# Ranks of a counting sort of graph edges: by matrix products instead of scans

## The diff under test

In the sort, the count with the comparison, the 64 scans and the sum over weighted rows are gone. For each pair of buckets, VectorE compares the keys; TensorE multiplies the 0/1 rows by a strictly upper triangular matrix (the number of edges of the same bucket and column in earlier partitions) and counts columns by products; ScalarE copies the first product out of PSUM, VectorE masks it, and TensorE adds it up in PSUM with an identity. The keys are turned by a product, stored in DRAM and read back to 128 partitions, so that 256 small products (one per column of edges, the two halves of the columns alternating) pick each edge's base. The layer-norm statistics and the fetch of the mixer's weights move into the sort. GpSimd scatters 128 columns in each of the two phases, not 136 and 120. In the projections, a block's three denominators are made between its products, and the third division comes after its values.

```diff
@@ -360,126 +362,272 @@
+        member = ph.sb("member", [P, BUCKETS, EJ], BF16)
+        owner = ph.sb("owner", [P, HALF, P], BF16)
+        number = ph.sb("number", [P, 2])
+        before = ph.sb("before", [P, 2, 2, EJ], BF16)
+        chosen = ph.sb("chosen", [P, 2, 2, EJ], BF16)
+        count = ph.sb("count", [P, BUCKETS, 2], BF16)
+        total = ph.sb("total", [P, BUCKETS], I32)
...
-            "a_done", "a_ready", "e_done", "rec_ready", "x_in", "weighed")
+        psE = ph.ps("psE", [P, 64, HEADS])
+        psP = [ph.ps(f"psP{u}", [P, 2, EJ]) for u in range(2)]
+        psS = ph.ps("psS", [P, 2, EJ])
+        psK = ph.ps("psK", [P, D])
+        psC = psK[:, 0:4 * BUCKETS].rearrange("p (b h k) -> p b h k", h=2, k=2)
...
+            for k in range(4):
+                sp.dma_start(we[k * ED:(k + 1) * ED, k * HEADS:(k + 1) * HEADS], w["We"]).then_inc(S.w_in, 16)
+            sp.wait_ge(S.keyT_ready, 1 + BASE)
+            sp.dma_start(G.key_dram.rearrange("h f p -> f h p"), keyT[:, :, :]).then_inc(S.key_out, 16)
+            sp.wait_ge(S.key_out, 16 + BASE)
+            for h in range(2):
+                sp.dma_start(owner[h * BUCKETS:(h + 1) * BUCKETS, :, :].rearrange("b f p -> b (f p)"),
+                             G.key_dram[h].rearrange("f p -> (f p)").partition_broadcast(BUCKETS)
+                             ).then_inc(S.key_in, 16)
+            sp.dma_start(G.X[:, :, :], w["x"].rearrange("(t p) d -> p t d", p=P)).then_inc(S.x_in, 16)
+            sp.wait_ge(S.blank_ready, 1 + BASE)
             for k in range(4):
                 n = NCH * REC // 4
                 sp.dma_start(G.rec_dram.rearrange("(p c) r -> p (c r)", p=P)[:, k * n:(k + 1) * n],
-                             blank[:, :]).then_inc(blanked, 16)
-            sp.dma_start(G.X[:, :, :], w["x"].rearrange("(t p) d -> p t d", p=P)).then_inc(x_in, 16)
-            sp.wait_ge(blanked, 64 + BASE)
-            sp.wait_ge(x_in, 16 + BASE)
+                             blank[:, :]).then_inc(S.blanked, 16)
+            for k, name in enumerate(("mix_wq", "mix_wk", "mix_wv")):
+                sp.dma_start(G.Q[:, :, (k + 1) * D:(k + 2) * D], w[name].rearrange("(c p) n -> p c n", p=P)
+                             ).then_inc(S.mix_in, 16)
+            sp.wait_ge(S.blanked, 64 + BASE)
+            sp.wait_ge(S.mix_in, 48 + BASE)
...
-            pool.memset(blank[:, :], -1.0).then_inc(blank_ready, 1)
-
-            pool.wait_ge(ranked, HALF + BASE)
-            pool.tensor_tensor(rank[:, 0:HALF], rank[:, 0:HALF], onehot[:, 0:HALF], ALU.mult).then_inc(weighed, 1)
-            pool.wait_ge(weighed, 1 + BASE)
-            pool.tensor_tensor(rank[:, 0:HALF // 2], rank[:, 0:HALF // 2], rank[:, HALF // 2:HALF],
...
-
-            def member(b, u):
-                dve.tensor_scalar(onehot[:, bass.ds(b, 1), :].rearrange("p a j -> p (a j)"), key[:, :],
-                                  col(G.iota512, b), 0.0, ALU.is_equal, ALU.add,
-                                  accum_out=col(bs.count, b)).then_inc(bs.counted, 1)
-            loop(dve, BUCKETS, member, 4)
-            bucket_starts_vector(dve, bs)
-
-            sl = Step(dve, slotted, 0, 12)
-            sl.did(dve.tensor_copy(G.edge_end[:, :], bs.end[:, :]))
-
-            def number(b, u):
-                hot = onehot[:, bass.ds(b, 1), :].rearrange("p a j -> p (a j)")
-                dve.tensor_tensor_scan(rank[:, bass.ds(b, 1), :].rearrange("p a j -> p (a j)"), hot, hot,
-                                       col(bs.first, b), ALU.add, ALU.bypass).then_inc(ranked, 1)
-            loop(dve, BUCKETS, number, 4)
-
-            for n in range(n_batches):
-                dve.wait_ge(e_done, 2 * n + 2 + BASE)
-                dve.tensor_tensor(rec[:, n * 64:(n + 1) * 64, 0:HEADS], psE[:, n],
-                                  be[:, :].unsqueeze(1).to_broadcast([P, 64, HEADS]), ALU.add).then_inc(rec_ready, 1)
-            dve.wait_ge(ranked, BUCKETS + BASE)
-            sl.do(dve.tensor_tensor(rank[:, HALF:], rank[:, HALF:], onehot[:, HALF:], ALU.mult))
-            sl.do(dve.tensor_reduce(slot[:, 0], rank[:, HALF:].rearrange("p b j -> p j b"), AX.X, ALU.add))
-            dve.wait_ge(weighed, 2 + BASE)
-            sl.do(dve.tensor_reduce(slot[:, 1], rank[:, 0:HALF // 2].rearrange("p b j -> p j b"), AX.X, ALU.add))
-            sl.do(dve.tensor_tensor(slot[:, 0], slot[:, 0], slot[:, 1], ALU.add))
-
-            sl.do(dve.tensor_copy(ka[:, :], slot[:, 0]))
...
+            dve.tensor_tensor(key[:, :], ka[:, :], kb[:, :], ALU.add).then_inc(S.key_ready, 1)
+            dve.wait_ge(S.key_ready, 1 + BASE)
+
+            def members(c):
+                for b in (2 * c, 2 * c + 1):
+                    dve.tensor_scalar(member[:, b], key[:, :], float(b), None, ALU.is_equal).then_inc(S.member_ready, 1)
+
+            def choose(c):
+                u = c % 2
+                dve.wait_ge(S.before_ready, c + 1 + BASE)
+                if c >= 2:
+                    dve.wait_ge(S.chosen_done, c - 1 + BASE)
+                dve.tensor_tensor(chosen[:, u], before[:, u], member[:, 2 * c:2 * c + 2], ALU.mult
+                                  ).then_inc(S.chosen_ready, 1)
+
+            def edge_bias(n):
+                dve.wait_ge(S.e_done, 2 * n + 2 + BASE)
+                dve.tensor_tensor(rec[:, n * 64:(n + 1) * 64, 0:HEADS], psE[:, :, :],
+                                  be[:, :].unsqueeze(1).to_broadcast([P, 64, HEADS]), ALU.add).then_inc(S.rec_ready, 1)
+            for c in range(AHEAD):
+                members(c)
+
+            rs = Step(dve, S.rec_step, 0, 8)
+            for c in range(PAIRS_B):
+                if c + AHEAD < PAIRS_B:
+                    members(c + AHEAD)
+                if c == 1:
+                    rs.did(dve.tensor_scalar(ka[:, :], dst[:, :], 6, 4, ALU.logical_shift_right,
+                                             ALU.logical_shift_left))
+                    rs.did(dve.tensor_scalar(kb[:, :], dst[:, :], 15, None, ALU.bitwise_and))
+                    rs.did(dve.tensor_scalar(src[:, :], src[:, :], P - 1, None, ALU.bitwise_and))
...
+                    rs.did(dve.tensor_copy(rec[:, :, 10], kb[:, :]))
+                    rs.did(dve.tensor_copy(rec[:, :, 8], src[:, :]))
+                choose(c)
+                if c in (15, 23, 31):
+                    edge_bias((c - 15) // 8)
+
+            bs = Step(dve, S.base_step, 0, 8)
+            dve.wait_ge(S.total_done, 1 + BASE)
+            bs.do(dve.tensor_scalar(total[:, :], psT, float(GROUP - 1), None, ALU.add))
+            shift = GROUP.bit_length() - 1
+            bs.do(dve.tensor_scalar(total[:, :], total[:, :], shift, shift, ALU.logical_shift_right,
+                                    ALU.logical_shift_left))
+            bs.do(dve.tensor_copy(padded[:, :], total[:, :]))
+            bs.do(dve.tensor_tensor_scan(end[:, :], padded[:, :], padded[:, :], 0.0, ALU.add, ALU.bypass))
+            bs.do(dve.tensor_tensor(first[:, :], end[:, :], padded[:, :], ALU.subtract))
+            bs.do(dve.tensor_tensor(first[:, :], first[:, :], mask[:, :], ALU.mult))
+            bs.do(dve.tensor_reduce(first_of[:, :], first[:, :], AX.X, ALU.add))
+            dve.wait_ge(S.base_done, 1 + BASE)
+            bs.do(dve.tensor_scalar(base[:, 0], psF, first_of[:, 0:1], None, ALU.add))
+            sl = Step(dve, S.slotted, 0, 12)
+            sl.did(dve.tensor_scalar(base[:, 1], base[:, 0], 8, 8, ALU.logical_shift_right, ALU.logical_shift_left))
+            sl.do(dve.tensor_scalar(base[:, 0], base[:, 0], 255, None, ALU.bitwise_and))
+            for k in range(2):
+                dve.tensor_copy(base16[:, :, k], base[:, k]).then_inc(S.base_ready, 1)
+            dve.wait_ge(S.key_in, 32 + BASE)
+            for k in range(4):
+                f = slice(k * P // 4, (k + 1) * P // 4)
+                dve.tensor_scalar(owner[:, f], owner[:, f], number[:, 1:2], None, ALU.is_equal).then_inc(S.owner_ready, 1)
+
+            rs.wait()
+            sl.did(dve.tensor_copy(G.edge_end[:, :], end[:, :]))
+            dve.wait_ge(S.x_in, 16 + BASE)
+            for t in range(NT):
+                tile_stats(dve, G, t).then_inc(S.stats, 1)
+            edge_bias(3)
+
+            dve.wait_ge(S.found, 1 + BASE)
+            sl.do(dve.tensor_copy(slot[:, :], psS[:, 0]))
+            halves = slot[:, :].rearrange("p (h f) -> p h f", h=2)
+            sl.do(dve.tensor_tensor(halves, halves, psB[:, :, :, 0], ALU.add))
+            sl.do(dve.tensor_tensor(ka[:, :].rearrange("p (h f) -> p h f", h=2), halves, psB[:, :, :, 1], ALU.add))
             sl.did(dve.tensor_scalar(kb[:, :], ka[:, :], 7, None, ALU.logical_shift_right))
             sl.do(dve.tensor_scalar(ka[:, :], ka[:, :], P - 1, None, ALU.bitwise_and))
-            sl.did(dve.scalar_tensor_tensor(out=place[:, :], in0=ka[:, :], scalar=float(NCH), in1=kb[:, :],
-                                            op0=ALU.mult, op1=ALU.add))
-            sl.wait()
```

(214 more changed lines are left out.)

18 lines of the change are left out of this document (2 added, 16 removed).

## The computation

```python
xn = _layernorm(x, axis=-1)
# graph attention of layer 0: edges bias a dense attention
q = xn @ Wq + bq; k = xn @ Wk + bk; v = xn @ Wv + bv
attn = jnp.einsum('bnhd,bmhd->bnmh', q, k) * scale
attn = attn.at[b_idx, loc_src, loc_dst].add(edge_attr @ We + be)
...
# linear-attention mixer of layer 0
q, k = elu(q * SCALE) + 1, elu(k) + 1          # from xn @ w_qkv.T
context = jnp.einsum('bhnd,bhne->bhde', k, v)
denom = jnp.einsum('bhnd,bhd->bhn', q, k.sum(axis=2))[..., None] + 1e-08
out = jnp.einsum('bhnd,bhde->bhne', q, context) / denom
...
```

## Baseline

| | us |
|---|---|
| median of 3 runs | 2886.87 |
| the profiled execution's own time | 2882.53 |
| its span | 2880.8 |
| start of the sort's first instructions | 5.50 |
| last instruction of the sort on VectorE starts | 146.56 |
| first statistics of the second phase start | 150.98 |
| TensorE busy in 0 to 165 us | 23.65 |
| TensorE busy in 165 to 360 us, granted clock 0.97 | 173.36 |
| TensorE busy in 360 to 560 us, granted clock 0.90 | 165.98 |

### Profiler output for the unedited kernel

The page is one execution under the profiler, slowest core; times in us unless marked ns, Lnnn a source line. Parts: engine busy times, 40 slices in busy tenths (PEclk is TensorE's granted clock), DMA queues, the critical chain, the costliest instruction groups (busy, mean ns, idle before and its releaser), DMA issues. The chain is left out here.

```text
span 2880.8 us, 44128 instructions
## 1 busy us (share of the span) xinstructions
PE 2257.8 (78%) x13736; PEld 1868.1 (65%) x13736; DVE 1767.0 (61%) x3045; ACT 1089.4 (38%) x2345; POOL 1038.5 (36%) x1110
## 2 busy tenths in 40 slices
PE   3069788666663996499999995989899879697885
PEld 2059776544442784499999984878699467396771
DVE  7964446399996663566666655667521368444775
ACT  0021211187775332366566651221222312324650
POOL 0377777366664300222222323200000027303654
PEclk9999988899998998699999997999899989799995
DMA  3031134400003221242322514211200010202545
GB/s 124 0 121 49 57 139 152 164 7 8 7 7 147 92 89 59 88 155 72 126 101 84 200 48 139 81 59 44 84 23 15 16 52 30 96 16 89 191 144 190
DMA packets 103181, 242.11 MB, mean 84 GB/s; under 512 B 35801, under 2 KB 40665, under 8 KB 100513
## 3 DMA queue, kind: packets, MB, share of 16 engines
q1 hardware_dynamic: 65840, 150.05, 14.6%
q0 software_dynamic: 37232, 90.62, 10.0%
HBM read 239.67 MB, written 79.56 MB: 111 GB/s over the span
## 5 line engine op out<-in xcount | busy, mean ns | idle before, releaser
L2749 POOL DMA_INDIRECT rec_dram<-rec,rec_place x256 | 273.2, 1067 | 85.7 <-issue 79.1
L690 PE MATMUL graph_psA<-graph_cols,graph_row 128*128 128x512 f16 x384 | 120.4, 397 | 149.3 <-DVE graph_row L663 117.3
L1793 PE MATMUL expertsA__psH<-expertsA__xh,expertsA__w1h 128*128 128x256 f32 x736 | 208.5, 283 | 9.5 <-DVE expertsA__w1l L1733 7.1
L1793 PE MATMUL expertsA__psH<-expertsA__xh,expertsA__w1l 128*128 128x256 f32 x736 | 207.6, 282 | 0.0
L1793 PE MATMUL expertsA__psH<-expertsA__xl,expertsA__w1h 128*128 128x256 f32 x736 | 207.4, 282 | 0.0
L660 DVE TENSOR_SCALAR graph_cols<-graph_number,graph_rec 128x512 f16<-128x512 f16 x384 | 172.1, 466 | 0.0
L599 POOL TENSOR_TENSOR graph_bias<-graph_hot,graph_rec 128x256 f32<-128x256 f16 x192 | 129.9, 677 | 83.7 <-DVE graph_hot L656 51.0
L1805 PE MATMUL expertsA__psY<-expertsA__w2h,expertsA__hh 128*128 128x512 f32 x368 | 147.9, 402 | 5.9 <-issue 5.9
L1793 PEld LDWEIGHTS expertsA__psH<-expertsA__xh,expertsA__w1h 128*128 128x128 f32 x736 | 140.4, 191 | 11.1 <-issue 7.3
L1805 PE MATMUL expertsA__psY<-expertsA__w2l,expertsA__hh 128*128 128x512 f32 x368 | 145.9, 396 | 0.0
L1805 PE MATMUL expertsA__psY<-expertsA__w2h,expertsA__hl 128*128 128x512 f32 x368 | 145.8, 396 | 0.0
(11 more groups left out here) (631 smaller groups left out, 7220.6 us busy)
## 6 DMA issues: line engine op xcount, KB each, us to landing
ys_dram<-expertsA__y SPq DMA_DIRECT2D x23, 512.0 KB, 2.8
ys_dram<-expertsB__y SPq DMA_DIRECT2D x23, 512.0 KB, 2.9
nmean_adj<-adj_dram SPq DMA_DIRECT2D x16, 512.0 KB, 3.5
av_dram<-aproj_av SPq DMA_DIRECT2D x8, 528.0 KB, 3.1
attn_v<-av_dram SPq DMA_DIRECT2D x8, 528.0 KB, 6.9
X<-in_x SPq DMA_DIRECT2D x1, 4096.0 KB, 18.2
rec_dram<-rec,rec_place POOLq DMA_INDIRECT x256
xh_dram<-lin_xh SPq DMA_DIRECT2D x8, 512.0 KB, 2.6
```

What stands on the lines that cost most here:

```text
L690: pe.matmul(psA[n][:, :], row16[:, n, i], cols[:, n, i], start=(i == 0), stop=(i == 1))
L1793: mm = pe.matmul(psH[(u * FC + f) % RING][:, 0:BLK], a[:, c, n], b[:, c], start=(c + k == 0), stop=(c == DC - 1 and k == 2))
L2749: pool.indirect_dma_start(out=G.rec_dram, out_offset=bass.IndirectOffsetOnAxis(ap=G.rec_place[:, j:j + 1], axis=0), in_=G.rec[:, j], in_of ...
```

## Expected

The prediction took VectorE alone to bound the sort; 43 us (sort) + 10 us (statistics) + 15 us (projections) = 68 us less, so 2819 us, range 2794 to 2846 us.

## On the chip

The edit saved 3.9% of the run time.

The changed kernel takes 2772.88 us (median of 4 runs, 2769.89 to 2776.94) against 2885.52 us for the kernel before in the same comparison: ratio 0.961, 95% interval 0.9593 to 0.9626, 112.6 us less. The range on record ended at 2794 us, and the gain is 1.66 times the forecast 68 us.

The account below looks back on a forecast made before the run.

Parts of the forecast that it names:

- the forecast 68 us: Whole kernel: predicted gain, 43 us from the sort, 10 us from the statistics and 15 us from the projections.
- VectorE bounds the sort: Sort: VectorE alone sets its time, without idle time (scans 65.1 us, comparisons 25.7 us), so work taken off it is gained.
- the price of the new sort: Sort: loop, serial tail and small products end near 107 us with the barrier, 43 us less than before.
- The loop of 32 bucket pairs: Sort: 1.5 us per pair, 48 us, plus 10 us for attribute products; from near 11 us to near 69 us.
- The 256 small products that pick each edge's base: Sort's tail: at about half of a full-precision weight load's 192 ns each, the 256 take 23 us.
- The serial small steps ahead of them: Sort's tail: counts and starts on small tiles some 7 us, then the first quarter of the owner comparison 3 us.
- all of it is gained: Statistics, 9.59 us at the head of the phase after the sort: moved behind the sort's comparisons while TensorE picks bases, all gained.
- the forecast 10 us: Linear-attention scan, the phase after the sort: gain counted for moving the statistics out of its head.
- The mechanism: Projections: TensorE idles 20.2 us for divisions; three fit under a block's products, so most of this goes, counted as 15 us.
- a lower clock: Projections: part of the gain from closing TensorE's idle time may be taken back by a lower granted clock.
- the strongest rival: Sort: 16-bit gains nothing, pairs over 3 us (96 us), picks 49 us; near 2893 us; chance of slower by over 0.2% 0.03.

## Afterwards

### Why the prediction was right in direction and too small in size

**The main cause of the measured gain is the sort's own arithmetic.** With the new sort alone the kernel took 2800.21 us against 2885.46 us, 85.2 of the 112.6 us. Before, VectorE did most of it alone, from 8 to 147 us: 65.1 us of scans, 25.7 us of counting comparisons, then the weighting and the sums, with half of the weighting on GpSimd beside it. The work is now spread over three engines, and VectorE keeps 13.6 us of masks and 11.0 us of comparisons in the loop over the buckets. The step of the prediction that VectorE bounds the sort, and that what leaves it is gained, was right. That it ran there without idle time was not: it waited 8.4 us ahead of the scans for count sums that stood behind the attribute products on TensorE. The new sort has no such wait; what that alone is worth was not run.

**The step that failed is the price of the new sort.** I had it end near 107 us; the next phase started at 78.4 us. The terms:

- The loop of 32 bucket pairs: 58 us forecast (1.5 us a pair and 10 us for the attribute products), from the hops between engines with two pairs in flight. It ran from 17.4 to 53.9 us, 36.5 us. Without the attribute products a pair took 0.88 us, and the six batches of them added 6.1 us. I had priced a round trip of two pairs at 3 us; it takes 1.76 us, with 0.60 us for the copy and 0.42 us for the mask.
- The 256 small products that pick each edge's base: 23 us forecast, about half of a weight load's 192 ns for each (exactly half would be 24.6 us). They took 6.3 us from first to last, with a pause of 2.5 us in it. A record's duration is not the distance to the next: these records last 162 ns and start 14 ns apart. The kernel before had shown that much, with eight full-precision two-column products in 0.95 us, (0.95 - 0.25) / 7 = 0.10 us apart, with durations of 0.25 us. But 256 at 0.10 us would still be 26 us. The rest of the miss is what 16 bits, 64 rows and the alternation between the halves of the rows do together; taken in order they started 24 ns apart.
- The serial small steps ahead of them: 7 us forecast for counts and starts; from the loop's end at 53.9 us to the comparison that marks each edge's bucket at 57.7 us it was 3.8 us. From there to the first small product it was 3.9 us, where I had 3.
- The other way: I had the loop start near 11 us; it started at 17.4 us, because the first key waited for the edge lists until 16.37 us (8.03 us before the change). The fetch of the edge attributes was issued in the same instant as theirs; issued behind them, it let the first key start at 10.14 us.

With the 4.8 us by which the statistics outlasted the small products, and 0.7 us for the final conversion and the barrier, these add up to the miss: 6.4 - 21.5 - 3.2 + 0.9 - 16.7 + 4.8 + 0.7 = -28.6 us. (150.98 - 107 is 44 us, where my sum took 43.)

**The statistics: the step "all of it is gained" failed, though the phase they left did shrink by the forecast 10 us.** They were to hide behind 23 us of small products. Those were over sooner, and the statistics held up the final conversion by 4.8 us. With statistics and weight fetch both back in their old place that conversion started 7.7 us earlier relative to the comparison ahead of the products. So of the 9.6 us only some 2 us were net gain, and 1.1 us counted at the start of the projections (272.0 against 273.1 us). The weights' earlier fetch was not run alone. In neither kernel did the splits wait for the weights, so it gained nothing there.

**The projections: right mechanism, wrong size.** The mechanism was that TensorE stood idle behind VectorE's divisions, and that spreading the denominators between the products closes the gaps. I had taken TensorE's 20.2 us of idle time, less something for a lower clock, as 15 us. With the spread denominators alone the kernel got 31.1 us faster (2854.38 against 2885.46 us). The idle time had a second price: in its wake TensorE ran at the lower of its two clock levels (1.2 GHz), with a granted clock of 0.50 in the 6 us behind the first wait of 4.04 us and of 0.86 to 0.95 over the stretches with divisions. TensorE's busy time in the phase fell from 165.98 to 155.13 us when the gaps closed. 20.2 + 10.9 = 31.1 us, of the 31.9 us by which that phase got shorter. The clock was raised by the change, where I had feared that it might fall. By the Trainium skill's page "TensorE: Matmul & The Clock Gate", section "What's actually happening", idle time sends the array to 1.2 GHz; the granted clock of 0.50 behind the gap and 1.00 in the stretches without one agrees. In the changed kernel the phase shrank by 22.9 us only, because GpSimd's scatters then ended it: with 8 scatters left out it took 169.7 us instead of 177.4.

**What the moves between phases did.** I had counted 10 us for the statistics and nothing against them. By the end of the projections the sort alone was 80.4 us ahead of the kernel before and the spread denominators alone 32.4 us, 112.8 us together; the whole change was 105.1 us ahead. So moving the statistics, the weight fetch and eight scatters took back 7.7 us: the sort got some 8 us longer by it, the scan some 9 us shorter, and the projections 9.0 us longer (177.4 against 168.4), 7.7 us of them for the eight scatters. The scatters taken out of the scan, so that it could end earlier, were waited for at the end of the projections. These are single profiled executions, and no run made the moves alone.

**The sum:** 85.2 (sort) + 31.1 (denominators) - 7.7 (moves) = 108.6 us, of 112.6 measured; the 4 us left are within the 95% intervals of the first two terms (80.5 to 89.7 and 28.0 to 38.1 us). In the profiled executions the phases behind the projections are 7.6 us shorter than before, although nothing in them was changed. Five of these microseconds lie between the start of the graph's construction and the first expert (654.4 and 655.7 us in two kernels with the old sort, 648.2 to 651.9 us in six with the new one, one execution each). It goes with the new sort; the reason was not tried. The other 2.6 us lie within the 1669.1 to 1675.0 us over which the last stretch varied between kernels.

**The loss by the strongest rival**, hops of over 3 us a pair and 49 us for the small products, was never near: the pair took 1.12 us with everything in it.

### What to carry to other kernels

Price a row of like instructions by the distance between starts, from a timeline of a row of the same type and size (at full precision and in 16 bits it differed by a factor of four here), and a pipeline over several engines by its slowest engine and by one round trip divided by the pairs in flight, not by the sum of the hops. Idle gaps of 4 us on TensorE cost twice here, as the wait and as the slower products behind it, so closing them gave more than the idle column said (31 us for 20). When work is moved behind another engine's work, and when a phase gets shorter, look at what ends next: here the statistics outlasted the small products, and GpSimd's scatters took over the end of the projections.

### What the runs showed of the hardware that was not expected

- Small 16-bit products on 64 rows, with the weights changed for each, start 14 ns apart when they alternate between the two halves of the rows, and 24 ns apart in order, both at a granted clock of 0.50. The Trainium skill's page "TensorEngine Tiling (Array Packing)", section Key Properties, says that different tiles can load weights and multiply in parallel; the trace agrees, with a factor of 1.7.
- A 2 MB fetch issued from ScalarE's queue in the same instant as the first of two 128 KB fetches from SyncE's made the first consumer of these start at 16.37 us; issued when they had landed, at 10.14 us. The Trainium skill's page "DMA: Bandwidth & Descriptors", section "Issuing engines are not separate DMA queues", says that transfers of all issuers run on the same 16 engines and interleave; the two start times agree.
- Comparisons of 256 columns without a running count start (1.44 - 0.22) / 9 = 0.14 us apart where the counting ones, with their extra read, had started 0.40 us apart.
